# Moving three small table passes of VectorE within the shared-expert stage of a mixture-of-experts kernel

**Trace summary.** How to read it: one execution, slowest core, us unless ns; L and a number is a source line. 1 busy time by engine, 2 the same in 40 slices (tenths; PEclk the granted TensorE clock), 3 DMA queues, 4 the chain that set the end, 5 groups by cost and what they waited for, 6 DMA issues and landing times.

```text
span 246.1 us, 5342 instructions
## 1 busy us (share of the span) xinstructions
PE 210.8 (86%) x1295; PEld 185.4 (75%) x1295; DVE 167.7 (68%) x539; ACT 131.6 (53%) x348; POOL 140.2 (57%) x146
## 2 busy tenths in 40 slices
PE   1666999797999997799999999979999999897760
PEld 1554778576888885587989979867998999787650
DVE  0662667885789789859999777467778777347520
ACT  3404666643974441138887675275677799524000
POOL 0588267270687558771778786777755444501460
PEclk9999999999799999999999999999999999999996
DMA  5846204166066325664677666544654211259420
GB/s 149 312 146 205 98 7 141 63 178 217 20 205 186 118 103 159 190 200 133 208 230 224 189 226 226 175 133 163 221 172 152 85 67 65 89 198 383 186 89 21
DMA packets 18989, 38.98 MB, mean 158 GB/s; under 512 B 3504, under 2 KB 11696, under 8 KB 18960
## 3 DMA queue, kind: packets, MB, share of 16 engines
q1 hardware_dynamic: 14400, 26.18, 32.1%
q0 software_dynamic: 4560, 12.46, 16.0%
HBM read 23.16 MB, written 8.26 MB: 128 GB/s over the span
## 4 chain that ended last, share of the span: by engine, by line
PE 36%; DVE 22%; POOL 12%; issue 11%; ACT 7%; DMA 6%; DVEq 2%; SPq 1%; ACTq 0%; POOLq 0%
POOL y_d L462 5%; DMA y_d<-ysb,didx 3%; DMA stage<-shared_w 3%; PE psG L770 3%; PE psG L768 3%; PE psG L769 3%; POOL rows L457 3%; PE psG L1018 3%; PE psX L731 2%; POOL early_w L448 2%; PE psG L760 2%; DVE xs L1116 2%; PE psX L732 2%; POOL xn L442 2%; PE psY L802 1%
## 5 line engine op out<-in xcount | busy, mean ns | idle before, releaser
L462 POOL DMA_INDIRECT y_d<-ysb,didx x47 | 47.7, 1016 | 31.2 <-DVE didx L1309 22.3
L457 POOL DMA_INDIRECT rows<-xn_d,gidx x32 | 33.0, 1030 | 10.5 <-issue 9.0
L448 POOL TENSOR_TENSOR W<-stage,W 128x256 fp32r<-128x256 f32 (+1 forms) x24 | 24.6, 1057 | 14.5 <-ACT W L528 14.5
L1086 DVE TENSOR_TENSOR hid<-act,psG 128x176 f32<-128x176 f32 (+1 forms) x58 | 20.1, 347 | 17.5 <-ACT act L550 16.4
L768 PE MATMUL psG<-W,xT 128*128 x94 | 30.7, 327 | 0.0
L770 PE MATMUL psG<-W,xT 128*128 x94 | 30.4, 324 | 0.0
L769 PE MATMUL psG<-W,xT 128*128 x94 | 30.3, 322 | 0.0
L577 ACT ACTIVATE ysb<-psY 128x256 f32<-128x256 f32 x47 | 18.1, 385 | 18.5 <-DMA y_d<-ysb,didx 10.9
L1076 DVE TENSOR_TENSOR xT<-psX,xT 128x256 fp32r<-128x256 f32 x55 | 23.3, 424 | 6.6 <-ACT xT L543 5.2
L543 ACT ACTIVATE xT<-psX 128x256 fp32r<-128x256 f32 x55 | 21.0, 383 | 6.7 <-PE psX L732 6.2
L550 ACT ACTIVATE act<-psG 128x176 f32<-128x176 f32 (+1 forms) x58 | 19.0, 327 | 9.7 <-PE psG L770 8.9
(11 more groups left out here) (201 smaller groups left out, 642.0 us busy)
## 6 DMA issues: line engine op xcount, KB each, us to landing
stage<-units SPq DMA_DIRECT2D x16, 608.0 KB, 3.7
fin<-y_d SPq DMA_DIRECT2D x8, 512.0 KB, 7.5
xg<-rows SPq DMA_DIRECT2D x24, 128.0 KB, 3.2
xT<-rows SPq DMA_DIRECT2D x23, 128.0 KB, 2.9
stage<-shared_w SPq DMA_DIRECT2D x5, 384.0 KB, 5.0
cw<-ctx_w SPq DMA_DIRECT2D x2, 512.0 KB, 7.1
xs<-xn SPq DMA_DIRECT2D x8, 128.0 KB, 2.3
xn_d<-xn SPq DMA_DIRECT2D x8, 128.0 KB, 1.8
```

Source lines behind the costliest of these rows:

```text
L448: ins = pool.tensor_tensor(dst, src, f32(hi), ALU.subtract)
L457: pool.indirect_dma_start(rows[:, row_place(t), :], None, xn_d, bass.IndirectOffsetOnAxis(ap=gidx2[:, t:t + 1], axis=0)).then_inc(s_gath[t ...
L462: pool.indirect_dma_start(y_d, bass.IndirectOffsetOnAxis(ap=didx[:, j:j + 1], axis=0), ysb[:, j % RY, :], None).then_inc(s_scat[j % RY], 16)
L1086: v.tensor_tensor(hid[:, u, 0:width], act[:, u, 0:width], psG[u][:, up:up + width], ALU.mult).then_inc(s_hid, 1)
```

**Starting point.**

| what | value |
|---|---|
| time, median of 3 runs | 250.89 us (250.24 to 253.99) |
| profiled execution: its own time, span of the trace | 247.93 us, 246.1 us |
| granted TensorE clock, mean | 0.985 |
| busy share: TensorE, VectorE, ScalarE, GpSimd | 86%, 68%, 53%, 57% |
| from 97 to 105 us: TensorE, VectorE busy | 4.44 us, 7.06 us of 8 |
| from 105 to 112 us: TensorE, VectorE busy | 6.43 us, 4.34 us of 7 |
| from 163 to 185 us: TensorE busy | 21.44 us of 22 |
| granted clock, 66 to 70 us; 70 to 222 us | 0.73; 1.00 |
| VectorE: big compare of `sorted_steps` (line 1283), of `owned_rows` (line 1297) | 1.38 us, 0.90 us |

**Reference program.**

```python
def _L0_ffn_ref(hidden_states, router_w, gate_w, up_w, down_w, shared_gate_w, shared_up_w, shared_down_w, se_gate_w):
    b, s, h = hidden_states.shape            # 4, 256, 256
    x = hidden_states.reshape(-1, h)
    probs = softmax(x @ router_w.T)          # 16 experts
    vals, idx = top_k(probs, 4)
    w_dense = zeros.at[arange(T)[:, None], idx].set(vals)
    moe_out = sum over e of w_dense[:, e, None] * ((silu(x @ gate_w[e].T) * (x @ up_w[e].T)) @ down_w[e].T)   # inner width 176
    shared = silu(x @ shared_gate_w.T) * (x @ shared_up_w.T) @ shared_down_w.T    # inner width 704
    shared = sigmoid(x @ se_gate_w.T) * shared
    return (moe_out + shared).reshape(b, s, h)
```

**Patch.**

`sorted_steps` goes from ahead of the seventh block's product (`block_hidden(6)`) to behind its remainder (`block_lo(6)`), `owned_rows` from there to behind `block_lo(7)`, and `expert_weights` from behind `block_lo(6)` to behind the last shared sum ahead of the steps (`add_shared(1, PRE)`), right before the first step. Since `expert_weights` now runs when the weights of late experts may be written over the temporaries, the buffers `pr` and `mx` get places of their own, and the raw router weights `rraw`, needed only at the start, go among the temporaries instead. The operations themselves are unchanged.

```diff
-        rraw = sb("rraw", [P, KD, NZ])
         rw = sb("rw", [P, 2, KD * NZ], F32R)
...
         cb = tmp("cb", [P, C_END])
+        rraw = tmp("rraw", [P, KD, NZ])
         cr = tmp("cr", [P, 2, P], F32R)
...
-        pr = tmp("pr", [P, NT, E2 + TOPK + 1])
+        pr = sb("pr", [P, NT, E2 + TOPK + 1])
...
-        mx = tmp("mx", [P, NT])
+        mx = sb("mx", [P, NT])
...
             block_hidden(5)
             sorted_rows()
             block_lo(5)
-            sorted_steps()
             block_hidden(6)
             add_shared(0, FB)
             block_lo(6)
-            expert_weights()
-            owned_rows()
+            sorted_steps()
             block_hidden(7)
             block_lo(7)
+            owned_rows()
             block_hidden(8)
             block_lo(8)
             for g in (GB, GB + 1):
                 x_lo(g)
             add_shared(1, PRE)
+            expert_weights()
             for n in range(T1, N + 2):
```

**Effect.** Run time went up by 1.0%.

The changed kernel took 251.32 us (median of 12 runs), the kernel before 248.87 us beside it on the same chips; the ratio is 1.0101, with a 95% interval from 1.0063 to 1.0139. The change makes the kernel some 2.5 us (1.6 to 3.5) slower. The profiled execution of the changed kernel took 250.31 us with a span of 248.5 us, 2.4 us over that of before.

A forecast was written before the change was run, and what follows sets the result against it. VectorE's order from 91.5 to 111.4 us was taken to set when the experts' stage begins; its steps summed to 1.9 to 2.8 us later, and 250.9 + 2.1 gave 253.0 us, between 251.0 and 255.3.

The forecast's parts named there:

- The sum: VectorE's list up to the first expert's product: gains and delays of the moved passes add to 1.9 to 2.8 us later.
- the seventh block's product starts some 2.45 us earlier: VectorE, seventh block: without the steps' table ahead, its product starts some 2.45 us earlier, and its low half too.
- the eighth still keeps 0.8 to 1.7 us of this: VectorE, eighth block: its product begins 0.8 to 1.7 us earlier, the table replacing experts' weights (1.07 us) and owned rows (2.47 us).
- the ninth 0.80 us later (0.8 to 1.7): VectorE, ninth block: owned rows ahead of it make product, low half and down product net 0.8 to 1.7 us late.
- the steps' table 5.1 us: VectorE behind the seventh low half: the table takes 5.1 us, perhaps 4.2, its compare 1.38 us beside GpSimd's subtraction.
- the owned rows between two blocks, 2.47 us: VectorE between eighth and ninth block: the owned rows delay the ninth product, low half and down product by 2.47 us.
- the experts' weights right ahead of the first expert, 1.07 us: VectorE before the first expert's product, which already begins the moment VectorE is free: the weights add another 1.07 us.
- the sorted rows loaded some 5 us later without harm: Loads of sorted rows: some 5 us later, but the first still lands near 106 us, ahead of its need.
- neither GpSimd's scatters nor TensorE give the delay back: After the stretch: scatters run back to back from 116.14 us, TensorE is 97% busy behind 163 us; no delay is recovered.
- The prediction's way to a larger loss: TensorE, experts' stage: waits of some 2.9 and 2.5 us drop the clock, sorted rows late: 257 us; over 2% slower 0.07.

**Why the prediction was right.**

**The main cause.** The change took a 5 us table, the steps' table, out of a place where VectorE would otherwise wait 2.77 us for TensorE's up product, and put it behind the seventh block's remainder, from where on VectorE's list sets the pace up to the first expert. With that table alone put back, the changed kernel's loss was gone: 0.9991 of the time before (0.9951 to 1.0032), and, in a trace with the clock at 1.00, 20.82 us from the sixth block's remainder to the first expert, where the whole change took 22.38 and the kernel before 20.52 us. With that table alone moved (and the buffers, which by themselves left the stretch at 20.54 us), the kernel took 1.0186 of the time before (1.0076 to 1.0296). Its stretch was 24.46 us: 2.10 us more up to the ninth block's remainder, and 1.84 us more behind it, where the clock was down to 0.50.

**The sum held.** The prediction said that without the table in front of it the seventh block's product starts some 2.45 us earlier, that the eighth still keeps 0.8 to 1.7 us of this, since the table (4.2 to 5.1 us) now stands there in place of the other two passes, and that these, put farther back, turn the gain into a loss. It counted a loss of 1.9 to 2.8 us for this stretch and settled on 2.1 us, 253.0 us in all against a before of 250.9 us. The traces show 1.86 us, and the times some 2.5 us (1.6 to 3.5), 251.32 us against 248.87 us. The steps of the sum, counted from the sixth block's remainder in each trace, came out near the lower bound: the seventh block's product 2.34 us earlier, the eighth 1.66 us earlier (forecast 0.8 to 1.7), the ninth 0.80 us later (0.8 to 1.7), the first expert's product 1.06 us later still, 1.86 us in all. Why 2.1 us and not the middle of its range, the prediction didn't say. Its total stands on three runs of the kernel before, whose median was 2.0 us above that of twelve; so the measured time lies only 0.3 us inside the stated 251.0 to 255.3 us, though the difference fits well.

**Why the lower bound.** The prediction gave the steps' table 5.1 us or, without GpSimd's subtraction beside it, 4.2 us; it took 4.09 us. Its compare of 128x705 elements took 0.90 us instead of 1.38, and the small addition before it 0.17 us instead of 0.53. In all five traces with the table at its old place the two took 0.53 to 0.54 and 1.38 to 1.39 us, and GpSimd's weight subtractions (the largest of 128x704 elements) ran beside the addition and the first part of the compare. The Trainium skill, page "SBUF — State Buffer", section "Who interferes with whom", says that a VectorE instruction with two inputs in SBUF contends with a GpSimd instruction that reads SBUF; these rows agree, with 0.84 us for the two.

**What the prediction named wrongly.** It booked the loss on the new places of the other two passes: the owned rows between two blocks, 2.47 us, and the experts' weights right ahead of the first expert, 1.07 us. As a sum over the whole list that comes out the same, because it also took both off from where they had stood, but as a cause it doesn't hold. With the experts' weights alone moved there, the stretch grew by 0.26 us, not by 1.07, since what is paid at the end had been saved ahead of the owned rows. The owned rows' place costs little of its own either: with the steps' table put back they stand behind the eighth block, and the stretch is 20.82 us. It may even help where the table stands late: with the owned rows left ahead of the eighth block TensorE idled 5.36 us at one time and its clock fell to 0.50, with them behind it the idle time was split into 1.61 and 2.50 us, and in the changed kernel's trace the clock stayed at 1.00.

**Off the path.** The prediction had the sorted rows loaded some 5 us later without harm. Counted from the sixth block's remainder the first of these loads was issued 4.63 us later (at 103.92 us, before at 97.78 us), and no wait of TensorE from 90 to 125 us ended with a load.

**Absorption.** The prediction held that neither GpSimd's scatters nor TensorE give the delay back. In the profiled pair the first scatter is 3.35 us late and the span only 2.4 us longer. The 3.35 us contain 1.51 us from ahead of the stretch, where the changed kernel's clock was 0.50 from 60 to 62 us and that of before 1.00, behind TensorE waits of the same length in both (1.01 and 0.32 us, before 1.00 and 0.32 us). The trace of the kernel with the table put back entered the stretch just as late (92.40 us), though the times of its runs were those of before; between these two equally late traces the first scatter differs by 1.56 us, just as the stretch does. Whether the late entry is an accident of the execution stays open: it stands (92.37 to 94.74 us) in all five traces of kernels in which the steps' table or the owned rows had moved (clock 0.50 to 0.57 from 60 to 62 us) and in none of the three others (1.00), but the changes to the order begin only behind it, and the buffers' places were the new ones in two of these three as well. What came back in the profiled pair, 1.1 us, came between the twelfth and the fifteenth scatter, which took 8.99 us before and 7.88 us after; in the six other traces it took 7.70 to 8.31 us. From the first scatter to the last, the eight traces take 97.3 to 98.6 us, with that of before the longest. So a give-back of under 1 us can be neither shown nor excluded: from the trace with the table put back to that of the whole change, 0.8 of the 1.56 us came back by the last scatter.

**The clock.** The prediction's way to a larger loss was that two waits of TensorE, some 2.9 and 2.5 us, drop the granted clock in this stage. They were 1.61 and 2.50 us, and in the changed kernel's trace the clock stayed at 1.00. In the changed kernel with the experts' weights put into VectorE's wait, which has the same waits of TensorE (1.60 and 2.50 us), it did fall: to 0.50 from 110 to 112 us, with 0.97 us more waiting for the ninth down product. So part of the executions of the changed kernel may pay that too; its mean clock over the compared runs was 0.962, and that of the kernel before, in the runs beside the experiments, 0.970. How many do, and whether that is the 0.6 us between the stretch's 1.86 us and the time's 2.5 us, stays open: the interval covers both. With the steps' table alone moved, TensorE idled 5.36 us and the clock went from 1.00 to 0.50 within that wait. The Trainium skill, page "TensorE: Matmul & The Clock Gate", section "HAM oscillation — how this bites in real kernels", tells of TensorE waits that return the clock to half speed; that trace agrees.

**What to carry to other kernels.**

Before a pass is moved off an engine's list "to let the next one start earlier", look at what that next one waits for without it: here the 5.19 us table gave way to a product that could start only 2.34 us earlier, because 2.77 us of the engine were then left empty. A pass taken out of such a wait and put behind it, where the engine sets the pace, was paid in full here: 4.09 us against the 2.34 us gained. To find the cause, count the idle time of the engine that sets the pace over the whole stretch, before and after: it grew from 3.3 to 6.2 us, and less 1.0 us of shorter work that is the loss. The prices of the passes in their new places add up to the same sum, but name the wrong cause.

**What was not expected of the hardware.**

The same waits of TensorE, 1.6 and 2.5 us with some 2 us of products between them, left the clock at 1.00 in one trace and were followed by 0.50 in another. With the clock down, VectorE waited 0.97 us more for the ninth down product's chain, about half of what the whole change cost in the stretch. The second surprise was that VectorE's addition of 15 elements a row took 0.53 us beside GpSimd's subtraction and 0.17 us without it. No run shows what it waited for there.
